# Two decoder layers on one core: the lanes' rounds without a release by SyncE, the gate product once, and new orders of work

## The chip, the cores and the metric

The kernel runs on one core of a Trainium2 chip. The metric is the time of one execution on the device in microseconds (us), as the median of several runs. The core's engines work side by side and wait for each other through semaphores: PE (TensorE, matrix products; PEld is its weight load), DVE (VectorE), ACT (ScalarE), POOL (GpSimd) and SP (SyncE, which issues most DMAs).

## The reference, cut to what matters

There are 32 batches of 112 tokens with 256 features, and a context of 375 tokens for each batch.

```python
x = x + L0_attn(layernorm(x), ...)        # 16 heads of 16, 4 key heads
x = x + L0_xattn(layernorm(x), ctx, ctx, ...)   # 16 heads of 64, causal, so only ctx[0:112] counts
x = x + L0_ffn(layernorm(x), ...)         # 1024 hidden, exact gelu, and a product made from the tokens themselves
x = x + L1_attn(layernorm(x), ...)        # 8 query heads, latent keys and values
x = x + L1_xattn(layernorm(x), ctx, mask, ...)  # 16 heads over 375 masked context tokens
x = x + L1_ffn(layernorm(x), ...)         # below
```

The last line is a mixture of experts. Its gate is taken from the mean over a batch's tokens; the two best of four encoder layers are run for each batch:

```python
gate_logits = x.mean(axis=1) @ gate_w.T + gate_b
_, top_idx = jax.lax.top_k(gate_logits, K)          # K = 2 of 4
gate_weights = jax.nn.softmax(gate_logits, axis=-1)
```

## The kernel before

The kernel has three passes over the batches. Pass 1 (lines 245 to 773) makes the two attentions of layer 0, pass 2 (775 to 1365) the feed-forward part of layer 0, the two attentions of layer 1, the last layer norm and the gate's logits, and pass 3 (from 1369) routes and runs the experts on 64 items. Rows go from pass to pass through DRAM (`xmid`).

In the first two passes there are four lanes, 0 to 3, and each has eight batches, one after the other; one batch of a lane is a round. Each lane has its own tiles, its own PSUM banks and its own set of semaphores. Lanes 0 and 1 are a pair, 2 and 3 another: their score products are interleaved, and the pairs are half a round apart. What an engine does for one batch is a generator, `batch(s, rd)`, cut into pieces by `yield`. A string of digits for each engine and pass, as `ORDER["pe2"]`, says whose next piece comes next: a digit is a lane, and 4 is a piece of the weights' preparation. So the order of work on each engine is written out by hand, and only semaphores order the engines among each other.

Names of the pieces of pass 2, for one lane s, in their order. On PE: tpXN (transpose the normalised rows), gram (small products), hid0, ctT (transpose the context), hid1, sec0, g2sec1, yff (the feed-forward part), KT0, KT1, V01 (keys and values of the context), tpA, laP, sc0, sc1, PFt, spV, woa (latent attention), tpB, yq, S0 to S7 (score products, for the row maxima), mxT, st0a, st0b, st0c, sp0, st1a, st1b, st1c, sp1 (scores again, transposed, and their product with the values, in two steps), OSt, ONt, yo (output product), gate1 (the ones-product, L1103) and gate2 (the gate product, L1108). On ACT: XT, ctT (copies), h0, h1 (Gelu, L1145), G2, CT2, KT0, KT1, V01, XTA, QL (copies), exA (Exp, L1170), PFt, V2OT, XTB, mxT, e0, e1, e2 (Exp, L1190), os0, e3, e4, e5 (Exp), os1, OT, xbar (L1201) and lrow (L1204). DVE makes layer norms (L1223 to L1229: statistics, aggregate, variance, then the normalised rows XN), maxima, masks and sums; POOL makes the inverse roots (L1349). "2.h0" is piece h0 of lane 2.

At the end of a round of pass 2, DVE normalises the lane's rows into XN (L1229). SP stores the rows to `out` (L866) and XN to `xmid` (L867). PE multiplies XN by a column of ones (gate1), ACT copies the result (xbar), PE multiplies that by the gate's weights (gate2), ACT copies the four logits (lrow), and SP stores them (L870). Then SP waits until all three stores and the next batch's loads have landed, clears the lane's semaphores and releases it:

```python
t.wait(x_out[s], 48)
if more:
    t.wait(x_in[s], 32)
t.wait(m_in[s], 16)
sp.sem_clear(slot_range[s]).then_inc(go[s], 1)      # L876; in pass 1 L338
```

Each engine begins a round by `wait_ge(go[s], ...)`, and `Tally` counts from zero what it has to wait for within the round.

Of the kernel before, what the change touches and what calls it, by code (L numbers as in the profile page):

```python
# [40 lines left out]
def offsets(parts):  # L41
    at, out = 0, {}
    for name, w in parts:
# [16 lines left out]
    "act1": ("321323232323211032033023212010320132013010012103103213023123032020312033123301320212120120013213"  # L60
            "320132201312031021301001210310321302312303202031203312330132021212012001321332013220131203102130"
            "100121031032130231230320203120331233013202121201200132133201322013120310213010012103103213023123"
            "032020312033123301320212120120013213320132201312031021301001210310321302312303202031203312330132"
            "021212012001321332013220131203102130100121031032130231230320203120331233013202121201200132133201"
            "322013120310213010012103103213023123032020312033123301320212120120013213320132201312031021301001"
            "21031032130231230320201201010111"),
    "act2": ("323322301222332323223233001120130120132300213100101101001120312323232323232323201012301201303120"
            "130101012233201320120133232032123233001120130120132300213100101101001120312323232323232323201012"
            "301201303120130101012233201320120133232032123233001120130120132300213100101101001120312323232323"
            "232323201012301201303120130101012233201320120133232032123233001120130120132300213100101101001120"  # L70
            "312323232323232323201012301201303120130101012233201320120133232032123233001120130120132300213100"
            "101101001120312323232323232323201012301201303120130101012233201320120133232032123233001120130120"
            "132300213100101101001120312323232323232323201012301201303120130101012233201320120133232032123233"
            "001120130120132300213100101101001120312323232323232323201012301201303120130101012233201320120133"
            "232032123233001120130120132300213100101101001120312323232323232323201012301201303101010101010101"),
    "act3": ("321032130210321032313213210231033222330302212103210032312313010023213302212310310310202121032100"
            "323123130100232133022123103103102021210321003231231301002321330221231031031020212103210032312313"
            "010023213302212310310310202121032100323123130100232133022123103103102021210321003231231301002321"
            "330221231031031020212103210032312313010023213302212310310310202121032100323123130100232133022123"
            "103103102021210321003231231301002321330221231031031020212103210032312313010023213302212310310310"  # L80
            "202121032100323123130100232133022123103103102021210321003231231301002321330221231031031020212103"
            "210032312313010023213302212310310310202121032100323123130100232133022123103103212020130211003231"
            "23130100223130321202101010110100"),
    "dve1": ("321433221332232324010011300132203021332230301321203201021310030210123133013023323223122102002011"
            "001103113221301233223030132120320102131003021012313301302332322312210200201100110311322130123322"
            "303013212032010213100302101231330130233232231221020020110011031132213012332230301321203201021310"
            "030210123133013023323223122102002011001103113221301233223030132120320102131003021012313301302332"
            "322312210200201100110311322130123322303013212032010213100302101231330130233232231221020020110011"
            "031132213012332230301321203201021310030210123133013023323223122102002011001103113221301233223030"
            "1321203201021310030210123101021011"),  # L90
    "dve2": ("332233220011001122332323230101223323230231230231023123230201310101010101010101201232332233223301"
            "010122030311002113232301012233232302312302310231232302013101010101010101012012323322332233010101"
            "220303110021132323010122332323023123023102312323020131010101010101010120123233223322330101012203"
            "031100211323230101223323230231230231023123230201310101010101010101201232332233223301010122030311"
            "002113232301012233232302312302310231232302013101010101010101012012323322332233010101220303110021"
            "132323010122332323023123023102312323020131010101010101010120123233223322330101012203031100211323"
            "230101223323230231230231023123230201310101010101010101201232332233223301010122030311002113232301"
            "0122332323023123023102312323020131010101010101010120123233010101"),
    "dve3": ("321032103232101032133302223332120110203232321310201303310122203130132021121000323232131020130331"
# [5 lines left out]
            "0122203130132022111030203232131020103310321220103130221011001100"),  # L105
    "pe1": ("321432344233223232344244444114414444402301023001010332230213320123013320302201210301310132001202"
            "313130120320332331232301320122021201200100123112301101331322031230122301332030220121030131013200"
            "120231313012032033233123230132012202120120010012311230110133132203123012230133203022012103013101"
            "320012023131301203203323312323013201220212012001001231123011013313220312301223013320302201210301"
            "310132001202313130120320332331232301320122021201200100123112301101331322031230122301332030220121"  # L110
            "030131013200120231313012032033233123230132012202120120010012311230110133132203123012230133203022"
            "012103013101320012023131301203203323312323013201220212012001001231123011013313220312301223013320"
            "302201210301310132001202313130120320332331232301320122021201200100123112301101331322031230122301"
            "3320302201210301310132001202313130120202101010111"),
# [39 lines left out]
class Tally:  # L154


    def __init__(self, eng):
        self.eng, self.seen = eng, {}
# [35 lines left out]
def build(nc, x, ctx, mask, wa, ca, ra, up, we, re_, gb, kc, kb, rtc, out, xmid, lg, mrow, sel, nb=B):  # L194
    with ExitStack() as es:
# [49 lines left out]
        with ExitStack() as phase:  # L245
# [51 lines left out]
            def _(sp):  # L297
# [21 lines left out]
                def batch(s, rd):  # L319
# [16 lines left out]
                    if more:  # L336
                        t.wait(x_in[s], 32)
# [4 lines left out]
                for s in LANES:  # L342
                    sp.wait_ge(go[s], quarter + 1)
# [1595 lines left out]
```

## Time and profile before

| | us |
|---|---|
| median of 3 runs | 3395.06 (3390.43 to 3395.11) |
| the profiled execution | 3394.1 |
| its span, first to last instruction | 3392.5 |
| pass 1, steady rounds | 22 to 923 |
| pass 2 | 924 to 2316 |
| pass 3 | 2316 to 3392 |

The span is the time from the first to the last instruction in one profiled execution; 1.6 us lie around it. The stages are read from the timeline. A row of the profile names an engine, a line of the kernel, an operation, and its output and inputs as out<-in; where an engine sat idle before an instruction, the row says for how long and what ended it ("<-").

### The profile page before, as it was taken

The page shows a single profiled execution, that of the slowest core. Times are in us where ns is not written, and L with a number is a line of the kernel's source. Part 1 is how long each engine was busy: PE and PEld are TensorE (multiplying, and loading weights), DVE is VectorE, ACT ScalarE, POOL GpSimd, SP SyncE. Part 2 cuts the span into 40 slices and gives each one's busy share as a digit, 9 for nine tenths or more (in the row PEclk, how much of TensorE's full clock was granted, in tenths as well). Part 3 has the DMA queues.
Part 4 walks back from the last instruction along what each step waited for, and adds up shares of the span by engine and source line. Part 5 has one row for each costly group of instructions (what it writes and reads, how often), then busy time and mean ns, then how long its engine had stood idle before and what let it go on. Part 6 is the DMA issues. An engine that isn't in the chain of part 4 may idle for free. (4 is left out here: it accounts for less than half of the span.)

```text
span 3392.5 us, 82037 instructions
## 1 busy us (share of the span) xinstructions
PE 3061.4 (90%) x31511; PEld 2440.0 (72%) x31511; DVE 2051.5 (60%) x6892; ACT 1899.9 (56%) x6467; POOL 398.3 (12%) x457
## 2 busy tenths in 40 slices
PE   6999999999797979798979797975999989999997
PEld 5777777777675757575757575754888878878886
DVE  4666667666546464646464646453677766667775
ACT  2665556655544444444545454543677767677775
POOL 2112211122000000010101010100111111111111
PEclk8999999999898989898989898986999999999999
DMA  3000000000110101010101010005011022020100
GB/s 116 16 16 15 12 13 15 16 14 19 33 51 9 33 9 32 9 32 9 33 8 33 8 33 8 10 7 193 18 18 18 16 60 59 17 62 14 18 15 9
DMA packets 63966, 95.74 MB, mean 28 GB/s; under 512 B 7218, under 2 KB 59010, under 8 KB 62034
## 3 DMA queue, kind: packets, MB, share of 16 engines
q1 hardware_dynamic: 55202, 82.74, 7.7%
q0 software_dynamic: 8368, 7.70, 1.9%
q8 instruction: 250, 4.10, 0.5%
q14 instruction: 146, 1.20, 0.1%
HBM read 72.04 MB, written 18.37 MB: 27 GB/s over the span
## 5 line engine op out<-in xcount | busy, mean ns | idle before, releaser
L1551 PE MATMUL bps<-BXT,Bwexp 128*128 128x112 f32 x3072 | 378.6, 280 | 5.1 <-ACT BXT L1681 2.7
L1551 PEld LDWEIGHTS bps<-BXT,Bwexp 128*128 128x128 f32 x3072 | 366.5, 196 | 19.3 <-ACT BXT L1681 6.1
L1664 ACT ACTIVATE BPT<-bps,Blow 112x112 f32<-112x112 f32 x1024 | 350.1, 437 | 15.3 <-DVE Blow L1781 15.3
L1315 DVE CUSTOM_DVE_ANT_0 PON<-pps,PMR 112x375 f32<-112x375 f32 x512 | 251.3, 544 | 136.4 <-PE pps L1055 136.1
L1664 ACT ACTIVATION_READ_ACCUMULATOR BPT<-bps,Blow 112x1 f32 x1024 | 275.5, 290 | 0.0
L1190 ACT ACTIVATE PPT<-pps,mcol 125x896 f32<-125x896 f32 x192 | 183.0, 1004 | 161.1 <-PE pps L1076 161.1
L762 POOL TENSOR_TENSOR rstd<-var,nhalf 112x1 f32<-112x1 f32 (+1 forms) x96 | 154.8, 1615 | 715.3 <-DVE var L659 503.6
L1629 PE MATMUL bps<-Bwexp,BPT 128*112 128x256 f32 x1024 | 238.4, 381 | 0.0
L1349 POOL TENSOR_TENSOR Prstd<-Pvar,nhalf 112x1 f32<-112x1 f32 x128 | 72.7, 568 | 1237.9 <-DVE Pvar L1225 1237.1
L1629 PEld LDWEIGHTS bps<-Bwexp,BPT 128*112 128x112 f32 x1024 | 173.8, 176 | 41.6 <-ACT BPT L1688 4.6
L583 ACT ACTIVATE PT<-PT,low 112x112 f32<-112x112 f32 x512 | 190.8, 377 | 16.1 <-DVE low L737 16.0
L1055 PE MATMUL pps<-PKT,PQM 32*112 32x375 f32 x1024 | 128.4, 572 | 76.2 <-DVE Pmx L1315 67.6
L1688 ACT ACTIVATE BPT<-bps,Bwexp 128x112 f32<-128x112 f32 x512 | 137.8, 428 | 65.4 <-PE bps L1551 65.4
L1830 POOL TENSOR_TENSOR Brstd<-Bvar,nhalf 112x1 f32<-112x1 f32 x128 | 88.4, 691 | 723.6 <-DVE Bvar L1751 723.6
L1780 DVE TENSOR_REDUCE Bmx<-bps 112x8 f32<-112x896 f32 x128 | 138.6, 1083 | 9.4 <-PE bps L1585 9.1
L1785 DVE TENSOR_TENSOR BPT<-BPT,Brec 112x896 f32<-112x896 f32 x128 | 139.8, 1092 | 4.4
L1598 PE MATMUL bps<-const,BPT 112*112 112x112 f32 x1024 | 119.5, 266 | 24.5 <-ACT BPT L1664 19.7
L402 PEld LDWEIGHTS ps<-CT,wa_sb 128*128 128x128 f32 x1024 | 125.2, 196 | 15.8 <-issue 4.7
L1598 PEld LDWEIGHTS bps<-const,BPT 112*112 112x112 f32 x1024 | 104.1, 137 | 41.3 <-issue 31.9
L1670 ACT ACTIVATE BPT<-bps 112x896 f32<-112x896 f32 x128 | 118.0, 950 | 20.2 <-PE bps L1598 19.1
L402 PE MATMUL ps<-CT,wa_sb 128*128 128x112 f32 x1024 | 128.4, 280 | 0.0
L915 PE MATMUL pps<-PXT,Pwa_sb 128*128 128x112 f32 x1024 | 127.5, 278 | 0.0
(306 smaller groups left out, 6927.0 us busy)
## 6 DMA issues: line engine op xcount, KB each, us to landing
Bwexp<-in_we SPq DMA_DIRECT2D x7, 2311.0 KB, 24.0
PCX<-in_ctx SPq DMA_DIRECT2D x24, 375.0 KB
out<-BY POOLq DMA_DIRECT2D x64, 112.0 KB, 3.0
BXIN<-xmid SPq DMA_DIRECT2D x61, 112.0 KB, 2.0
Bwexp<-in_we SPq DMA_DIRECT2D x7, 770.0 KB, 5.5
Brexp<-in_re SPq DMA_DIRECT2D x7, 672.0 KB, 10.7
XIN<-in_x SPq DMA_DIRECT2D x32, 112.0 KB
CX<-in_ctx SPq DMA_DIRECT2D x32, 112.0 KB
```

What stands on the lines that cost most here:

```text
L402: m = mm(bk[:, j * T:(j + 1) * T], wt[:, c, m2 * 128:(m2 + 1) * 128], rhs[:, c, :], start=(c == 0), stop=(c == C2 - 1))
L583: m = A(PT[s][:, h, :], PT[s][:, h, :], ACT.Exp, bias=low[s][:, h:h + 1], accum_out=sums[s][:, h:h + 1])
L762: g.tensor_tensor(rstd[s][:, 0:n], var[s][:, 0:n], nhalf[0:T, 0:n], ALU.pow).then_inc(rstd_ready[s], 1)
L1190: A(PT[s][0:KP, k, :, :].rearrange("p (i v) q -> p i (v q)", i=2), PS[s][0:KP, :, 0:QW], ACT.Exp, bias=mcol[:, k, bass.ds(rd + s * quarter ...
L1315: m = v.tensor_tensor_reduce(out=ON[s][0:T, i * LC:(i + 1) * LC], in0=bank[s][i][0:T, 0:LC], in1=MR[s][:, :], scale=1.0, scalar=-3.0e38, o ...
L1551: m = mm(o[:, j * T:(j + 1) * T], wt[:, c, n0 + j * 128:n0 + (j + 1) * 128], rhs[:, c, :], start=(c == 0), stop=(c == 1))
L1598: m = transpose(bank[s][i][0:T, v * T:(v + 1) * T], PT[s][0:T, 8 * c + 4 * i + v, :], ident[0:T, 0:T])
L1629: m = mm(b0[0:T, 0:D], HT[s][:, mt, :], W(s, "l2", FT)[:, mt, :], start=(mt == 0), stop=(mt == FT - 1))
L1664: m = A(PT[s][0:T, h, :], bank[s][i][0:T, v * T:(v + 1) * T], ACT.Exp, scale=0.25, bias=low[s][:, h:h + 1], accum_out=sums[s][:, h:h + 1])
L1688: m = A(HT[s][:, mt, :], bank[s][g][:, j * T:(j + 1) * T], ACT.Relu, bias=wc(s, "b1")[:, mt:mt + 1])
L1780: chained(v.tensor_reduce(mx[s][:, eight], PS[s][0:T, :, 0:QW].rearrange("p i (v k) -> p i v k", v=4), AX_X, ALU.max))
L1785: v.tensor_tensor(PT[s][0:T, eight, :], PT[s][0:T, eight, :], rec[s][:, eight].unsqueeze(2).to_broadcast((T, 8, T)), ALU.mult).then_inc(so ...
```

## The change

Four things are changed, in passes 1 and 2 above all.

- The semaphores of a lane are no longer cleared between rounds. `Tally` starts from rd times what a round adds to each semaphore. Only round 0 waits for `go`; in later rounds DVE (in pass 1 PE too) waits for `x_in`, the loaded rows. SP clears once, at the end of the pass.
- The last normalise of a round writes to a tile of its own, XO, and `xmid` is stored from there. In pass 2 the addition `X = XIN + fb2` moves behind the normalised context, where it waits for the stores of the round before.
- The ones-product and ACT's copy stay for each batch; the copy goes into a column of one shared tile. One product with the gate's weights for all 32 batches stands at the end of the pass, and one addition by DVE writes the logits. The pieces gate2 and lrow, the DMA of the logits and one step of the routing are gone.
- All strings but one of `ORDER` are new. In pass 3 little is different: one pair of neighbours is swapped in each round, and the first and last rounds are arranged anew.

The strings of pass 2, read as pieces, from 0.st0b of one round of lanes 0 and 1 to the first KT0 of lane 2's next, on PE before:

```
0.st0b 1.st0b 3.yo 2.gate2 0.st0c 1.st0c 3.gate1 0.sp0 3.gate2 1.sp0 2.tpXN 0.st1a 1.st1a 2.gram 3.tpXN 0.st1b
1.st1b 3.gram 2.hid0 0.st1c 1.st1c 3.hid0 0.sp1 1.sp1 0.OSt 2.ctT 1.OSt 3.ctT 0.ONt 2.hid1 1.ONt 2.sec0
3.hid1 0.yo 1.yo 3.sec0 2.g2sec1 0.gate1 1.gate1 2.yff 0.gate2 1.gate2 3.g2sec1 3.yff 2.KT0
```

and after:

```
0.st0b 1.st0b 2.tpXN 3.yo 0.st0c 1.st0c 2.gram 3.gate1 0.sp0 1.sp0 2.hid0 0.st1a 1.st1a 3.tpXN 2.ctT 2.hid1
3.gram 0.st1b 1.st1b 2.sec0 2.g2sec1 0.st1c 1.st1c 2.yff 3.hid0 0.sp1 1.sp1 3.ctT 0.OSt 1.OSt 3.hid1 3.sec0
0.ONt 1.ONt 3.g2sec1 3.yff 0.yo 1.yo 2.KT0
```

ACT's Gelu and Exp pieces in the same stretch and the rest of a round, before and after:

```
before: 2.h0 3.h0 2.h1 3.h1 0.h0 1.h0 2.exA 0.h1 1.h1 3.exA 0.exA 1.exA 2.e0 3.e0 ... 2.e5 3.e5 0.e0 1.e0 ... 0.e5 1.e5
after:  2.h0 2.h1 0.e4 1.e4 0.e5 1.e5 3.h0 3.h1 0.h0 2.exA 0.h1 3.exA 1.h0 1.h1 0.exA 1.exA 2.e0 3.e0 ... 2.e5 3.e5 0.e0 1.e0 ... 0.e3 1.e3
```

At the start of pass 2 the new string of PE has 0.tpXN ahead of 3.hid1; the string of pass 1 begins with six pieces of preparation (4) between the first pieces of lanes 2 and 3 and has six in a row later, ahead of the first pieces of lanes 0 and 1.

The diff, cut (the strings are left out, and the first lines of a round are shown for PE in pass 1: DVE's in both passes wait for `x_in` in the same way ahead of the layer norm, and ACT, POOL and pass 2's PE only lose the wait for `go`). The parts after the first are, in order: SP, PE and DVE in pass 1, and SP, PE, ACT and DVE in pass 2:

```diff
 class Tally:
-    def __init__(self, eng):
-        self.eng, self.seen = eng, {}
+    def __init__(self, eng, rd=0, each=None):
+        self.eng, self.seen = eng, {num: rd * n for num, n in each.items()} if each else {}
@@ -325,6 +329,7 @@
+                        sp.wait_ge(x_out[s], 16 * rd)
                         sp.dma_start(next_x[s][:, :], xmid[s * quarter, :, :]).then_inc(weights_late, 16)
...
-                    t.wait(x_out[s], 16)
-                    if more:
-                        t.wait(x_in[s], 32)
-                    sp.sem_clear(lane_range[s]).then_inc(go[s], 1)
+                    if not more:
+                        t.wait(x_out[s], 16)
+                        sp.sem_clear(lane_range[s]).then_inc(go[s], 1)
@@ -408,8 +412,11 @@
-                    pe.wait_ge(go[s], rd + 1)
-                    pe.nop().then_inc(started[s], 1)
+                    if rd == 0:
+                        pe.wait_ge(go[s], 1)
+                        pe.nop().then_inc(started[s], 1)
+                    else:
+                        pe.wait_ge(x_in[s], 32 * rd)
                     transposes(b0, CX[s], C2).then_inc(tp_psum[s], 1)
@@ -709,6 +720,8 @@
                     t.wait(y_psum[s])
+                    if rd:
+                        dve.wait_ge(x_out[s], 16 * rd)
                     chained(v.tensor_tensor(X[s][:, :], XIN[s][:, :], b1[0:T, 0:D], ALU.add))
@@ -864,19 +883,12 @@
-                    sp.dma_start(xmid[bass.ds(b, 1), :, :].rearrange("a t d -> (a t) d"), XN[s][:, :]).then_inc(x_out[s], 16)
-                    yield
-                    t.wait(gate_ready[s], 2)
-                    sp.dma_start(lgt[bass.ds(rd + s * quarter, 1), :], lrow[s][:, :]).then_inc(x_out[s], 16)
-                    yield
-                    t.wait(x_out[s], 48)
-                    if more:
-                        t.wait(x_in[s], 32)
-                    t.wait(m_in[s], 16)
+                    sp.dma_start(xmid[bass.ds(b, 1), :, :].rearrange("a t d -> (a t) d"), XO[s][:, :]).then_inc(x_out[s], 16)
+                run_order(sp, ORDER["sp2"], batch, quarter)
+                sp.wait_ge(all_prepared, 4)
+                for s in LANES:
+                    sp.wait_ge(x_out[s], 32 * quarter)
                     sp.sem_clear(slot_range[s]).then_inc(go[s], 1)
@@ -1100,16 +1113,14 @@
-                        m = mm(b0[:, c:c + 1], XN[s][:, c * 128:(c + 1) * 128], const[0:T, KC["ones"][0]:KC["ones"][1]], start=True, stop=True)
-                    m.then_inc(gate_psum[s], 1)
-                    yield
-                    t.wait(gate_ready[s])
-                    for c in range(C2):
-                        m = mm(b1[0:1, 0:E], xbar[s][:, c:c + 1], gate[:, c, :], start=(c == 0), stop=(c == 1))
+                        m = mm(b1[:, c:c + 1], XO[s][:, c * 128:(c + 1) * 128], const[0:T, KC["ones"][0]:KC["ones"][1]], start=True, stop=True)
                     m.then_inc(gate_psum[s], 1)
                 run_order(pe, ORDER["pe2"], batch, quarter)
                 for s in LANES:
-                    pe.wait_ge(go[s], base + quarter)
+                    pe.wait_ge(gate_ready[s], quarter)
+                for c in range(C2):
+                    m = mm(bank[0][0][0:B, 0:E], xbar[:, c, :], gate[:, c, :], start=(c == 0), stop=(c == 1))
+                m.then_inc(prep, 1)
@@ -1198,20 +1210,15 @@
-                    A(xbar[s][:, :], b0[:, 0:C2], ACT.Copy, scale=1.0 / T).then_inc(gate_ready[s], 1)
-                    yield
-                    t.wait(gate_psum[s])
-                    A(lrow[s][:, :], b1[0:1, 0:E], ACT.Copy).then_inc(gate_ready[s], 1)
+                    A(xbar[:, :, rd + s * quarter], b1[:, 0:C2], ACT.Copy, scale=1.0 / T).then_inc(gate_ready[s], 1)
@@ -1224,25 +1231,25 @@
                     normalise(XIN)
-                    if rd == 0:
-                        dve.wait_ge(row_loaded, 2 + 16)
-                    v.tensor_tensor(X[s][:, :], XIN[s][:, :], fb2, ALU.add).then_inc(vec_done[s], 1)
...
                         v.tensor_scalar(CX[s][:, k, :], CX[s][:, k, :], cmv[s][:, k, 0:1], crstd[s][:, k:k + 1],
                                         ALU.subtract, ALU.mult).then_inc(cn_ready[s], 1)
-                    yield
+                    if rd == 0:
+                        dve.wait_ge(row_loaded, 2 + 16)
+                    else:
+                        dve.wait_ge(x_out[s], 32 * rd)
+                    v.tensor_tensor(X[s][:, :], XIN[s][:, :], fb2, ALU.add).then_inc(vec_done[s], 1)
+                    yield
+                    t.wait(vec_done[s])
...
-                    normalise(X)
+                    normalise(X, XO)
                 run_order(dve, ORDER["dve2"], batch, quarter)
-                for s in LANES:
-                    dve.wait_ge(go[s], base + quarter)
+                dve.wait_ge(prep, 4)
+                dve.wait_ge(loaded, 8 * 16)
+                v.tensor_tensor(lgt[:, :], bank[0][0][0:B, 0:E], gbt[:, :], ALU.add).then_inc(all_prepared, 1)
```

## Rows read from the trace of the kernel before

**Rows 1.** The page, busy time of each engine and its share of the span.

```profile
PE 3061.4 (90%) x31511; PEld 2440.0 (72%) x31511; DVE 2051.5 (60%) x6892; ACT 1899.9 (56%) x6467; POOL 398.3 (12%) x457
```

**Rows 2.** Windows: length, busy us of PE, PEld, DVE, ACT, POOL, granted clock, DMA share, GB/s.

```profile
567.20:674.92 107.72, 104.46 (x960) 82.07 (x961) 71.89 (x269) 65.22 (x206) 19.41 (x12) 1.00 0.05 14
1436.22:1606.00 169.78, 152.44 (x1712) 113.10 (x1700) 91.00 (x368) 77.24 (x204) 12.79 (x20) 0.92 0.07 20
1436.00:1527.00 91.00, 89.83 (x906) 70.98 (x900) 41.98 (x160) 45.53 (x128) 10.59 (x16) 1.00 0.12 34
1527.00:1590.00 63.00, 49.79 (x665) 33.47 (x668) 41.85 (x181) 25.30 (x63) 1.10 (x2) 0.84 0.01 2
1428.00:1435.00 7.00, 6.34 (x72) 4.43 (x72) 1.52 (x5) 3.09 (x8) 0.55 (x1) 0.55 0.06 17
1428.41:1473.22 44.81, 43.32 (x584) 34.38 (x585) 17.37 (x59) 21.28 (x51) 5.19 (x8) 0.93 0.08 22
```

**Rows 3.** Waits of PE from 1100 to 2100 us: in total, times, longest.

```profile
PE pps L1055 <- DVE Pmx L1315: 49.2, 45, 2.8
PE pps L1070 <- ACT PPT L1190: 12.4, 20, 1.1
```

**Rows 4.** Timeline around the rounds' border of lanes 2 and 3: start, length.

```profile
1426.21 0.41 DVE L1229 TENSOR_SCALAR PXN<-PX,Pmv,Prstd 112x256 f32<-112x256 f32 x1
...
1427.02 0.56 SPq L867 DMA_DIRECT2D xmid<-PXN  x1
...
1428.41 0.68 PE L1070 MATMUL pps<-PMXT,msel 32*125 32x112 bf16 x16 [1.13 <-ACT PPT L1190]
...
1432.60 0.24 PE L1108 MATMUL pps<-Pwz_sb,Pxbar 128*1 128x4 f32 x4
...
1436.22 0.43 DVE L1223 BATCH_NORM_STATS2 Pst<-upx 112x6 f32<-112x256 f32 x1 [1.15 <-SPq L876]
...
1437.96 0.40 DVE L1229 TENSOR_SCALAR PXN<-upx,Pmv,Prstd 112x256 f32<-112x256 f32 x1
...
1438.41 0.41 PE L894 MATMUL pps<-const,PXN 112*128 112x112 f32 x2
```

**Rows 5.** Waits in the whole span.

```profile
DVE Pst L1223 <- SPq L876: 17.6, 19, 1.6
...
DVE st L657 <- SPq L338: 14.8, 7, 2.1
```

**Rows 6.** ACT's groups in the whole span, and its timeline at 1498 us.

```profile
L1190 ACT ACTIVATE PPT<-pps,mcol 125x896 f32<-125x896 f32 x192 | 183.0, 1004 | 161.1 <-PE pps L1076 161.1
...
L1145 ACT ACTIVATE PPT<-pps,ca_sb 128x112 f32<-128x112 f32 x256 | 68.5, 378 | 15.9 <-PE pps L919 15.7
...
L1145 ACT ACT_TABLE_LOAD x16 | 20.5, 1283 | 0.3
L1170 ACT ACT_TABLE_LOAD x16 | 20.5, 1283 | 0.3
...
1498.21 1.28 ACT L1170 ACT_TABLE_LOAD   x1
1499.51 0.39 ACT L1170 ACTIVATE PPT<-PPT,Pneg 112x112 f32<-112x112 f32 x1
```

**Rows 7.** Waits of PE in pass 1, from 200 to 800 us.

```profile
PE ps L396 <- DVE ON L708: 7.6, 11, 0.7
PE ps L482 <- ACT OT L540: 7.4, 11, 0.9
```

**Rows 8.** Waits of PE from 20 to 110 us.

```profile
PE ps L396 <- DVEq L645: 2.1, 1, 2.1
```

**Rows 9.** Timeline at the beginning of pass 2.

```profile
947.34 1.94 PE L915 MATMUL pps<-PXT,Pwa_sb 128*128 128x112 f32 x16
...
948.80 0.40 DVE L1229 TENSOR_SCALAR PXN<-upx,Pmv,Prstd 112x256 f32<-112x256 f32 x1
```

**Rows 10.** Timeline at the end of pass 2.

```profile
2316.07 0.12 DVE L1702 MEMSET Bitems<- 1x68 int32 x1 [4.47 <-PEq L776]
```

More of the change, by code:

```diff
@@ L319, in batch @@
                 def batch(s, rd):
-                    t = Tally(sp)
+                    t = Tally(sp, rd, each[s])
                     yield
@@ L390, in batch @@
                 def batch(s, rd):
-                    t = tallies[s] = Tally(pe)
+                    t = tallies[s] = Tally(pe, rd, each[s])
                     b0, b1 = bank[s]
@@ L532, in batch @@
                 def batch(s, rd):
-                    t = Tally(act)
+                    t = Tally(act, rd, each[s])
                     b0, b1 = bank[s]
@@ L647, in batch @@
                 def batch(s, rd):
-                    t = Tally(dve)
+                    t = Tally(dve, rd, each[s])
                     b0, b1 = bank[s]
@@ L757, in batch @@
                 def batch(s, rd):
-                    t = Tally(pool)
+                    t = Tally(pool, rd, each[s])
                     def inverse_root(n):
@@ L790, in build @@
             slot_range = [span_of(q) for q in slot_list]
+            per_round = dict(x_in=32, m_in=16, x_out=32, xn_ready=4, tp_psum=4, tp_ready=5, g_psum=2, g_ready=3, ct_psum=2, ct_ready=2,
+                             h_psum=2, h_ready=2, y_psum=3, var_ready=5, rstd_ready=5, cn_ready=3, kv_psum=4, kv_read=4, la_psum=3,
+                             la_ready=3, s_psum=10, mx_ready=10, mt_psum=1, small_ready=2, st_psum=7, p_ready=7, o_psum=1, on_ready=2,
+                             sp_psum=3, sp_ready=2, gate_psum=1, gate_ready=1, vec_done=23)
+            each = [{slot_list[s][names.index(n)].num: k for n, k in per_round.items()} for s in LANES]
             added = sem("added")
@@ L888, in batch @@
                 def batch(s, rd):
-                    t = tallies[s] = Tally(pe)
+                    t = tallies[s] = Tally(pe, rd, each[s])
                     b0, b1 = bank[s]
@@ L1119, in batch @@
                 def batch(s, rd):
-                    t = Tally(act)
+                    t = Tally(act, rd, each[s])
                     b0, b1 = bank[s]
@@ L1213, in batch @@
                 def batch(s, rd):
-                    t = Tally(dve)
+                    t = Tally(dve, rd, each[s])
                     b0, b1 = bank[s]
@@ L1233, in residual @@
                         chained(v.tensor_tensor(X[s][:, :], X[s][:, :], bk[0:T, 0:D], ALU.add))
-                    dve.wait_ge(go[s], rd + base)
-                    dve.nop().then_inc(started[s], 1)
+                    if rd == 0:
+                        dve.wait_ge(go[s], base)
+                        dve.nop().then_inc(started[s], 1)
+                    else:
+                        dve.wait_ge(x_in[s], 32 * rd)
                     layernorm(XIN)
@@ L1344, in batch @@
                 def batch(s, rd):
-                    t = Tally(pool)
+                    t = Tally(pool, rd, each[s])
                     def inverse_root():
```

238 lines of the change are left out of this document (121 added, 117 removed).

## Prediction

> **What bounds the kernel now.** The page's first part comes first: PE is busy for 90% of the span, ACT for 56% [rows 1]. That is an average, so the stretches come next. A steady round of pass 1 lasts 107.72 us with PE busy for 104.46 at clock 1.00: at most 3.26 us can be won there. A round of pass 2 lasts 169.78 us with PE busy for 152.44 at clock 0.92, and it has two halves. From 1436 to 1527 us PE works 89.83 of 91.00 us at clock 1.00; from 1527 to 1590 it works 49.79 of 63.00 us at clock 0.84 [rows 2]. The waits name what fills the second half: PE waits in L1055 for the row maxima of DVE (49.2 us in 1000 us, six rounds) and in L1070 for the exponentials of ACT (12.4 us) [rows 3]. These are the score pieces S0 to S7 and st; in the new strings they stand in the same sequence, so their waits should stay.
>
> Next question: does anything wait for the release? The last pieces of a round and the first of the next are told apart by the timeline [rows 4]. Lane 2 normalises its last rows at 1426.21 us; the stores go out; the ones-product is read, the gate product (L1108) runs at 1432.60 between other PE work; SP clears; DVE may begin the next round at 1436.22, 1.15 us of its own idle time; the new XN is ready at 1437.96+0.40 = 1438.36, and PE takes it at 1438.41. So 1438.41−1426.21 = 12.2 us lie between the two rounds of lane 2. DVE waited for SP's clear in 19 places of pass 2, 17.6 us in all, and in 7 of pass 1, 14.8 us [rows 5]; among PE's waits SP's clear doesn't appear. But PE had little else to do: from 1428 to 1435 us its granted clock was 0.55, after the 1.13 us of idle time before 1428.41 [rows 2, 4]. For lanes 0 and 1 the same release falls into the 91 us where PE is full [rows 2], so nothing is late there.
>
> **The price of the release, at most.** Between 1428.41 (0.st0b, the point where both orders have done the same) and 1473.22 us (2.KT0) PE is busy for 43.32 of 44.81 us: 1.49 us idle. The 6.34 us at clock 0.55 would take 6.34×0.55 = 3.5 at 1.00, so 2.85 us are lost to the clock; with the 1.13 ahead of it a handoff costs 1.49+2.85+1.13 = 5.5 us [rows 2, 4]. There are seven, so 38 us are the most that pass 2 can get from this place.
>
> **What the new order makes of it.** Releasing earlier, lane 2 has its XN some 2.5 us after the last normalise (begin, aggregate, POOL's power, normalise: 1436.22 to 1438.36 without the wait before it is 2.14, and a semaphore each side), about 1428.7. I laid the new sequence of PE down from 1428.41 with durations of the same pieces in the round of before. The work of the stretch alone is 44.81−1.49−2.85 = 40.5 us, less four gate products (0.24 the longest; with their weight loads some 0.3 each, estimate): 39.3. But the new pieces hang on ACT now. 2.h0 and 2.h1 stand between the exponentials of the pair (0, 1): ACT's string per pair goes from h0, h0, h1, h1 to 2.h0 2.h1, 0.e4 1.e4 0.e5 1.e5, 3.h0 3.h1, 0.h0, 2.exA, 0.h1, 3.exA, 1.h0 1.h1, 0.exA. From 0.e2 to 1.os1 ACT has eight exponentials of 1.004 us and eight gelu instructions of 0.38, which with two table loads of 1.283, the copies and so on make about 16.5 us, while PE has about 20 [rows 6]; PE must wait in short pieces for whichever comes last. The walk gives 0.9 us at 2.hid1, whose context copy stands behind 0.e3 on ACT, and 2.4 us over the st and sp pieces: 3.3 us. So 2.KT0 begins at 1428.41+39.3+3.3 = 1471.0 instead of 1473.22, 2.2 us earlier; two ones-products of lanes 0 and 1 (taken at 0.4 each, an estimate from the 0.24 us of a gate product, which has as many matmuls but less weight to load) are still to come, and half of one load (0.6) where 2.exA and 0.h1 alternate later. 2.2−0.8−0.6 = 0.8 us for each of seven handoffs: −6 us (range −3 to +2 a round: −21 to +14).
>
> **The table loads themselves.** Gelu stands for L1145, Exp for L1170 and L1190; each change between them along ACT's string has had a load. There are 16+16 = 32 in pass 2 [rows 6], four a round, and counting changes in the old string gives 32. In the new string the same count gives 60: eight a round from the second on, 28 more, 28×1.283 = 35.9 us of ACT. A load that begins at 1498.21 ends at 1499.49, and the exponential behind it begins at 1499.51 [rows 6]: 1.3 us is the price. ACT's idle time of that half (45.53 busy of 91 [rows 2]) covers the most of it; the part that I let through is in the sum above (0.6 and some of the 3.3).
> The Trainium skill ("ScalarE: Activation LUTs", what a table load costs) speaks against this change more loudly: it gives about 1283 ns for the load and about 1380 ns of drain, 2.66 us for each switch. By that, 28 switches would take 75 us of ACT, and a kernel with all of them on the path 3384.5+75 = 3459 us. The trace agrees on the first number, and the 0.02 us between load and exponential leave no room for the second, so I give that 1 in 100, inside D.
>
> **The gate product.** Before, each batch had a two-step product on PE, a copy of four numbers on ACT, inside its idle time, and a DMA; now one product at the end. PE's part is in the 39.3 above. Were ACT's idle time gone, the copy's removal would win at most 32 times the 0.38 us of a gelu, 12 us; with half of its time idle I take nothing.
>
> **The counting semaphores.** The new waits for loaded rows (x_in, on DVE and in pass 1 on PE) ask for what SP asked for before its clear, one engine fewer between; behind the waiting layer norm on DVE stand the other lanes' score pieces, for which PE waits. The rows are asked for in the round before, so I take 0; were they late, it would be a wait such as those for SP now, 1.6 us at the longest [rows 5], 7×1.6 = 11 us for one lane.
>
> **The stored rows.** Writing XO in place of XN has the same shape and place, so it costs nothing. The addition of fb2 moves behind the normalised context on DVE and waits for the store of the round before: that store was issued at 1427.02 [rows 4], and the addition stands tens of us later, when DVE is busy for less than half (41.98 of 91 us [rows 2]). Were it on the path, it would be 0.42 us a batch, 13 us in all. Queued behind it on DVE are only pieces of the next products.
>
> **Pass 1.** PE's waits are for ON (7.6 us in 600) and for the copy OT (7.4) [rows 7], 1.4 and 1.3 us of the 3.26 a round; no wait there is SP's. The new string puts other lanes' pieces ahead of ONt and o0, whose inputs are then ready. I take 1.0 of 2.7 back in each of eight rounds: −8 us. Bounds: all 3.26, −26; and a new order that waits as much again elsewhere, +7.
> **Beginnings and ends.** The string of pass 1 begins with six foldings and has six more in a row later; there is 2.1 us of waiting for the last of them now [rows 8], and the lanes (0, 1) begin after them: +2.5 (0 to +6). In pass 2, 0.tpXN now stands ahead of 3.hid1; PE comes there at 947.34, while XN is normalised from 948.80 for 0.40 [rows 9]: 949.2−947.34 = +1.9, taken as +2. At its end, DVE is idle for 4.47 us before the first routing instruction [rows 10], while the ones- and gate products, the gate DMA and two clears follow each other; now the ones-product, one gate product, one addition and four clears do, without a DMA of the logits: −1 (−3 to +1). Pass 3 has one neighbouring swap a round, where PE has no gap: 0 (−3 to +3).
>
> **Sum.** +2.5−8+2−6−1+0 = −10.5 us. On the profiled execution's 3394.1 us (span 3392.5 and 1.6 around it) that is 3383.6; the median of the runs is 1 us above it: **3384.5**.
>
> **Rivals.**
> A, the likeliest: as summed, a small gain because only the gaps of the handoffs are open: 3362 to 3388. Chance 0.42.
> B: the release lies on pair (2, 3)'s own cycle, the walk's new waits are too pessimistic, and the clock stays up through the handoff. Then the −6 becomes −38: 3352. For it: clock 0.55 and a 12.2 us handoff [rows 2, 4]; against it: PE has 43.32 of 44.81 us of work there. Chance 0.10.
> C: the waits only change places; what the handoff gives, the loads and the beginnings take back: within 6.8 us of 3395, which is 0.2% and what a measurement of this kernel can tell from no change. For it: the 89.83 of 91 us. Chance 0.25.
> D, the other side: ACT's table loads come onto PE's path, in the place between 2.h1 and 0.e4 where both engines are nearly full. Every load there that PE waits for costs 1.283 us. Eight of 28 on the path eat the whole gain of 10.5; from (10.5+6.8)/1.283 = 14 of 28 the kernel is measurably slower; with all, 3384.5+35.9 = 3420. For it: L1070 already waits for L1190 in 20 places [rows 3]; against it: these waits are 12.4/20 = 0.6 us on average, and ACT is idle half of the time. Chance 0.23.
>
> **Numbers.** Forecast 3384.5. The range leaves out the most of B and the upper half of D: 3358 to 3410. Faster by over 0.2% is A and B, with nothing of A inside the bound: 0.52; within: 0.25; slower: 0.23. A alone would be 3362 to 3388.
>
> **What the profile after would show.** The waits for SP's clear are gone from DVE; 2.5 to 4 us, not 12.2, lie between lane 2's rounds; no gate product or gate DMA per batch; 61 table loads in all. Under A a round of pass 2 takes 168 to 170 us and pass 1's 106 to 107.5; the stretch of clock 0.55 is gone or shorter. B shows rounds of 164 to 165 us. D shows rounds over 171 us, and PE's waits for L1145, L1170 and L1190 up by 15 us and more in 1000. The prediction is wrong if the score half changes its length (its pieces keep their sequence, but their neighbours don't), or if pass 1's waits for ON and OT go elsewhere undiminished.

## The result and the profile after

The changed kernel takes 3379.34 us (median of 5 runs, 3374.73 to 3381.32) beside 3395.06 us for the kernel before (median of 5): a ratio of 0.9955, 95% interval 0.9942 to 0.9969. It is faster. 3384.5 us were forecast, with a range from 3358 to 3410; the gain is 15.7 us where 10.5 were summed. Its profiled execution has a span of 3379.8 us, 12.7 less than before. Lines of the kernel after are some 4 to 13 higher than before: L1223 and L1229 are now L1230 and L1236, L1055 is L1068, L1070 is L1083, L1022 is L1035, L915 is L927, L1145, L1170 and L1190 are L1157, L1182 and L1202.

The total came out right and its pieces wrong. The table shows what the two traces say when the same places are compared in both, as the difference after less before; each trace is of one execution. "Rest of round 0" goes from the first KT0 to the first 0.st0b, "seven rounds" from there to the eighth 0.st0b.

| stretch | forecast, us | by the two profiles, us |
|---|---|---|
| pass 1, beginning and eight rounds | +2.5−8 = −5.5 | −11.7 |
| pass 2, its beginning up to the first KT0 | +2 | +0.4 |
| pass 2, rest of round 0 | 0 | +2.1 |
| pass 2, seven rounds | −6 | +3.1 |
| pass 2, end | −1 | −0.5 |
| pass 3 | 0 | −6.1 |
| sum | −10.5 | −12.7 |

How far one execution stands for the kernel can be read from a second trace of the changed kernel, of its second set of runs (below). There the seven rounds of pass 2 take 1191.2 us together, in place of 1194.3; the kernel before took 1191.2. The end of pass 2 takes 39.1 us there, 36.7 in the first trace and 37.3 before. So +3.1 and −0.5 lie within what two executions differ by, but the −6 of the rounds is in neither. Pass 1 with the beginning of pass 2 gave 11.3 us in the first trace and 8.4 in the second.

The handoff looks as it was drawn. The timeline of the kernel after, at the place of [rows 4], first DVE and then PE:

```profile
1417.11 0.41 DVE L1236 TENSOR_SCALAR PXO<-PX,Pmv,Prstd 112x256 f32<-112x256 f32 x1
1417.44 0.42 DVE L1230 BATCH_NORM_STATS2 Pst<-upx 112x6 f32<-112x256 f32 x1
...
1419.16 0.40 DVE L1236 TENSOR_SCALAR PXN<-upx,Pmv,Prstd 112x256 f32<-112x256 f32 x1
...
1421.53 0.63 PE L906 MATMUL pps<-const,PXN 112*128 112x112 f32 x2
...
1435.26 2.04 PE L927 MATMUL pps<-PXT,Pwa_sb 128*128 128x112 f32 x16 [0.82 <-ACT PCT L1150]
```

DVE begins the next round at once, and lane 2's first piece runs on PE 4.4 us after the last normalise, where it was 12.2. The 0.82 us at 2.hid1 are there too (0.9 was expected), behind the context copy of ACT. But the stretch at the lower clock is as it was: 7 us at 0.55, as from 1428 to 1435 us before [rows 2].

```profile
1418.00:1425.00 7.00, 5.87 (x64) 4.31 (x67) 2.94 (x13) 3.87 (x8) 1.41 (x2) 0.55 0.18 47
```

The same round in three windows, from 0.st0b to 2.KT0, from there to 0.sc1 and from there to the next 0.st0b. The columns are as in [rows 2]. Kernel before:

```profile
1428.41:1473.22 44.81, 43.32 (x584) 34.38 (x585) 17.37 (x59) 21.28 (x51) 5.19 (x8) 0.93 0.08 22
1473.22:1536.83 63.61, 63.22 (x490) 49.26 (x489) 31.53 (x128) 30.27 (x88) 5.94 (x9) 1.00 0.11 35
1536.83:1598.90 62.07, 46.40 (x645) 29.91 (x646) 42.09 (x183) 26.49 (x66) 1.65 (x3) 0.83 0.02 5
```

and after:

```profile
1419.31:1462.16 42.85, 42.03 (x560) 33.13 (x561) 13.54 (x48) 23.33 (x49) 3.67 (x6) 0.93 0.08 23
1462.16:1526.81 64.65, 64.15 (x497) 50.14 (x496) 32.71 (x133) 32.51 (x91) 6.84 (x11) 1.00 0.12 34
1526.81:1590.07 63.26, 46.63 (x646) 30.15 (x646) 43.87 (x190) 26.82 (x67) 2.20 (x4) 0.83 0.01 4
```

So the handoff gives back 44.81−42.85 = 1.96 us (2.2 in the walk), the middle takes 1.04 again, for two ones-products and ACT's loads (0.8+0.6 were set down), and the score half, for which nothing was set down, takes 1.19 here and 1.35 on the average of seven rounds (442.3 us in all, 432.9 before). The rest of round 0 (+2.1) has the same middle and score half in it. The score half is where PE waits; its waits from 1100 to 2100 us, with total, times and longest, beside [rows 3]:

```profile
PE pps L1068 <- DVE Pmx L1328: 41.5, 36, 2.8
PE pps L1035 <- DVE PPT L1303: 15.8, 12, 2.5
PE pps L1083 <- ACT PPT L1202: 12.8, 18, 1.1
```

The wait of L1035 for DVE's normalised probabilities was 7.8 us in 6 places before. DVE's string says why: before it reads "0.smA 2.S4 3.S4 1.smA" (smA sums and normalises the latent attention), after "2.S4 0.smA 3.S4 1.smA", so lane 0's probabilities come behind two row maxima of lane 2 (0.47 us each from start to start).

The granted clock has a part in it too. Of the kernels with Gelu, four traces have all seven score halves at clock 0.83 to 0.84: the halves take 63.2 us on average with the new strings of pass 2 (the changed kernel, also with the old strings of pass 3) and 62.5 and 62.4 with the old ones (pass 2's alone put back, and all). At a like clock the new order costs 0.7 us. The rest of the 1.35 is there because four of the seven halves of the kernel before ran at 0.89.

ACT has 60 table loads in pass 2, as counted from its string, and one in pass 1; before, there were 32 in pass 2 [rows 6]. ACT's groups of the kernel after:

```profile
L1157 ACT ACT_TABLE_LOAD x30 | 38.5, 1283 | 0.5
L1182 ACT ACT_TABLE_LOAD x23 | 29.5, 1283 | 0.4
L1202 ACT ACT_TABLE_LOAD x7 | 9.0, 1283 | 0.1
```

Pass 1: a window of one round, and PE's waits from 200 to 800 us, where [rows 7] had 7.6 and 7.4 us:

```profile
449.80:556.40 106.60, 104.30 (x962) 81.77 (x962) 71.65 (x269) 65.71 (x204) 19.32 (x12) 1.00 0.05 14
```

```profile
PE ps L400 <- DVE ON L719: 5.6, 11, 0.7
PE ps L489 <- ACT OT L547: 2.9, 6, 0.5
PE ps L463 <- ACT PT L570: 2.0, 5, 0.4
```

### The profile page after: what moved, and what is told of

Same layout as the page of the kernel before. It is cut to its first block and busy times, and to the rows that moved or that the text cites. A ratio compares the mean times of both kernels' runs of the same rounds, so it can differ in the third digit from the quotient of the medians.

```text
span 3379.8 us, 81462 instructions
## 1 busy us (share of the span) xinstructions
PE 3066.6 (91%) x31387; PEld 2439.9 (72%) x31387; DVE 2044.4 (60%) x6892; ACT 1934.5 (57%) x6463; POOL 397.0 (12%) x457
## 5 line engine op out<-in xcount | busy, mean ns | idle before, releaser
L1202 ACT ACTIVATE PPT<-pps,mcol 125x896 f32<-125x896 f32 x192 | 183.8, 1004 | 189.6 <-PE pps L1089 189.5
L1068 PE MATMUL pps<-PKT,PQM 32*112 32x375 f32 x1024 | 132.1, 587 | 64.5 <-DVE Pmx L1328 55.8
L1240 DVE TENSOR_TENSOR PX<-PX,pps 112x256 f32<-112x256 f32 x96 | 40.0, 417 | 177.1 <-PE pps L977 93.4
L747 DVE CUSTOM_DVE_ANT_0 PT<-ps,constb 112x112 f32<-112x112 f32 x512 | 104.5, 270 | 61.8 <-PE ps L509 61.7
L927 PE MATMUL pps<-PXT,Pwa_sb 128*128 128x112 f32 x1024 | 128.6, 279 | 5.7 <-ACT PCT L1150 5.7
```

Source lines behind the costliest of these rows:

```text
L1068: m = mm(bank[k][i][0:T, 0:LC], QM[k][g, c, v, :], KT[k][g, c, :], start=True, stop=True)
L1202: A(PT[s][0:KP, k, :, :].rearrange("p (i v) q -> p i (v q)", i=2), PS[s][0:KP, :, 0:QW], ACT.Exp, bias=mcol[:, k, bass.ds(rd + s * quarter ...
```

## The experiments

All medians are read as ratios to the kernel before on the same chip, whose own median moved between 3390.6 and 3395.1 us from one set of runs to the next. The ratios are those on record, with their 95% intervals; the quotient of the two medians differs from them by up to 0.0013. Windows and waits are of one execution of each kernel. The changed kernel itself had 0.9955 in its first set and 0.9969 (0.9957 to 0.9981) beside the last three runs.

**Where the gain sits: old strings in one pass at a time, then in all.** The strings of pass 1, of pass 2 (less the removed pieces), of pass 3, and all of them were put back, and the rest of the change stayed.

```diff
-    "pe1": (new string), "act1": ..., "dve1": ..., "sp1": ..., "pool1": ...
+    "pe1": (string of before), "act1": ..., "dve1": ..., "sp1": ..., "pool1": ...
```

Pass 1's:

> The changed kernel with all five strings of pass 1 as they were before; the semaphores still count on and SP releases nothing between rounds. Theory: the 10 to 12 us that pass 1 gained come from the new strings alone, since PE never waited for SP there; the gain goes, rounds take 107.7 us again and the whole is about 3389 us. Rival: they come from the missing release (DVE's 14.8 us of waiting for it); then pass 1 stays at about 106.3 us a round and the whole at 3379 us.

3391.94 us, 1.001 (0.9996 to 1.0024). A round takes what it took before, and the theory holds: pass 1's gain is its strings', and the missing release alone gives nothing. Its window:

```profile
453.90:561.50 107.60, 104.44 (x965) 82.11 (x962) 71.82 (x268) 65.07 (x205) 19.40 (x12) 1.00 0.05 14
```

Pass 2's:

> The changed kernel with the strings of pass 2 as they were before, less the removed pieces (the gate product, its copy, the stores of the logits, the clears). Theory: without a release the old strings lose only the gate products (some 0.3 us each, four a round) and the wait at the handoff: rounds of 168.5 to 169.5 us, 32 table loads in pass 2, no late XN at the pass's beginning; the whole some 8 to 14 us under the changed kernel, 3365 to 3371 us. Rival: the new strings are what fills the handoff; with the old ones rounds are 170.2 us as before and the whole is 3377 us or more.

3382.18 us, 0.9971 (0.9957 to 0.9986): the theory falls, and the rival holds. Rounds of 171.0 us on average (170.2 before, 170.6 with the new strings) say that in pass 2 neither the missing release nor the missing gate products shorten a round under the old order. The rival's reason holds as well: handoffs take 44.85 us on average, 44.73 before and 42.78 with the new strings, so it is the new strings that gain there; the middle and the score half take it back. And 1.2 us for four gate products were an overestimate: in handoffs at clock 0.93 PE is busy for 43.1 us here and for 43.3 before.

Pass 3's:

> The changed kernel with the strings of pass 3 as they were before. Theory: the 6 us that pass 3 gained in the two profiles come from its strings (first rounds some 3 us, one swap a round some 0.1 to 0.3 each); they go, and the whole is about 3385 us. Rival: they come from elsewhere (the state in which pass 2 leaves the engines, or where the weight DMAs fall), and the whole stays at about 3379 us.

3384.24 us, 0.9972 (0.9958 to 0.9985). From the first stored item of pass 3 to the 51st of 64 its profile has 800.7 us, the changed kernel's 795.6, the one before 801.1. So the strings of pass 3 give some 5 us, as the theory said. The medians alone could not tell (0.9972 beside 0.9955 and 0.9969), but all traces divide this way: 793.0 to 796.7 us in the nine with the new strings of pass 3, 800.2 to 801.1 in the four with the old. The stores of the first and fifth item, with the new strings and with the old:

```profile
2390.88 0.89 POOL L1854 DMA_DIRECT2D out<-BY  x1 [2.58 <-DVE BY L1825]
2448.38 0.84 POOL L1854 DMA_DIRECT2D out<-BY  x1 [2.94 <-DVE BY L1825]
...
2392.22 0.89 POOL L1854 DMA_DIRECT2D out<-BY  x1 [2.58 <-DVE BY L1825]
2451.50 0.84 POOL L1854 DMA_DIRECT2D out<-BY  x1 [2.94 <-DVE BY L1825]
```

57.5 us in place of 59.3: the first rounds give 1.8 us there, in every trace. After that a round of four items takes 61.7 us in place of 61.9 at clock 1.00, which is the swap's 0.2. The first item comes 80.2 to 84.9 us after the first routing instruction with the new strings and 79.2 to 83.7 with the old, so no gain shows ahead of it.

All of them:

> The changed kernel with all strings as before, less the removed pieces: the counting semaphores, the own tile and the one gate product without any new order. Theory: the gain is the strings' (pass 1 and pass 3); the semaphores by themselves are worth nothing that can be measured: 3390 to 3397 us, ratio 0.998 to 1.002. Rival: the missing release is worth a part that the runs with one pass's old strings hid, and the whole is 3386 us or less.

3394.8 us, 1.0008 (0.9996 to 1.002). The theory holds: the counting semaphores, the own tile and the one gate product are worth nothing by themselves, though DVE's waits for SP's clear, 17.6 and 14.8 us before [rows 5], are gone from this trace. The whole gain is the orders', of pass 1 and pass 3 by the table above. Whether the new order of pass 1 needs the missing release was not run: no kernel had the new strings and the release. Pass 3 gains by its order with a release: it clears and releases its lanes between rounds in both kernels.

**DVE's neighbours.**

```diff
 DVE, pass 2, in each round:
-    3.S3 1.mxA 2.S4 0.smA 3.S4 1.smA 2.S5
+    3.S3 1.mxA 0.smA 2.S4 3.S4 1.smA 2.S5
```

This run was the first on record; the later expectations call it the first run.

> The changed kernel with one pair of neighbours of DVE's string in pass 2 put back in each round: 0.smA (sums and normalises the latent attention of lane 0) ahead of 2.S4 (row maxima), as before the change. Theory 1: that swap makes lane 0's probabilities some 1.1 us late, PE waits for them in the score half (2.45 us against 1.29+0.22), and this is why pass 2 gained nothing; put back, a round of pass 2 takes 169.4 to 169.6 us in place of 170.6, and the whole some 8 us less than the changed kernel, about 3371 us. Rival: the wait only moves to the row maxima of lane 2, which now come later; rounds stay at 170.6 us and the whole at about 3379 us.

3366.85 us, 0.9933 (0.9913 to 0.9953). The place is right. Against the changed kernel's 0.9955 and 0.9969 the gain is 7 to 12 us, where 8 were expected; its slowest execution (3370.5 us) is faster than the fastest of the changed kernel (3374.7), though on another chip. The traced execution is the fastest of six (3359.17 us); its rounds take 168.0 us on average, 2.6 less, where 1.1 were expected. In its sums PE's waits seem only to move, as the rival has it:

```profile
PE pps L1068 <- DVE Pmx L1328: 53.1, 48, 2.8
...
PE pps L1035 <- DVE PPT L1303: 10.0, 12, 1.7
```

5.8 us less at L1035, 11.6 more at L1068 in the same 1000 us. But PE ran there at different clocks, and where it works faster it waits longer for the others. At a like clock the theory's microsecond of waiting is there: two score halves of this run are at 0.83 and 0.84, one of them the first line below, with PE idle for 62.58−46.97 = 15.6 us, where the changed kernel has 63.26−46.63 = 16.6. On the wall that is 0.6 us (62.6 in place of 63.2). The rest of the 2.6 is granted clock, in the handoff and in the score half:

```profile
1689.00:1751.58 62.58, 46.97 (x645) 30.27 (x646) 43.84 (x190) 26.75 (x67) 2.19 (x4) 0.83 0.02 5
...
1414.95:1455.83 40.88, 39.19 (x560) 31.14 (x561) 13.55 (x48) 23.29 (x49) 3.66 (x6) 1.00 0.09 25
1520.46:1582.81 62.35, 45.31 (x644) 29.41 (x645) 43.85 (x190) 26.75 (x67) 2.19 (x4) 0.89 0.02 5
```

The handoff with the same pieces takes 40.88 us at clock 1.00 and 42.85 at 0.93; the score half 62.35 at 0.89 and 63.26 at 0.83.

**Is that the swap's doing, or chance?** The same edit in rounds 0 to 3 only, and the changed kernel once more.

> As the first run, but DVE's neighbours put back in rounds 0 to 3 only; 4 to 7 are those of the changed kernel. In the first run PE's waiting in the score half stayed as long (16.5 against 16.6 us a round) and most of the 2.6 us a round came out as time at the lower clock. Theory: the late probabilities of lane 0 are what brings that on, round by round; rounds 0 to 3 take 167 to 169 us with their handoffs at 41 to 41.6 us, rounds 4 to 7 take 170.5 us with handoffs at 42.8; the whole about 3372 us. Rival: the lower clock is a matter of how an execution happens to run; then rounds of both kinds stand in both halves.

> The changed kernel itself once more, beside the other two. Theory: its clock is the same in every execution, seven handoffs at 42.6 to 42.9 us and rounds of 170.3 to 171.2 us, 3376 to 3382 us. Rival of chance: some handoffs at 41 us and rounds of 167 to 168 us.

3375.11 us, 0.995 (0.9931 to 0.9969), and 3378.91 us, 0.9969. In the first, the seven handoffs take 42.8, 41.9, 40.9, 40.9, 41.6, 42.8 and 42.6 us: the first four follow a round with the edit. Three of these four are short, and so is the fifth, which follows a round without it; the score half of round 4, also without the edit, was the shortest of all (58.9 us). In the changed kernel run again, five handoffs take 42.8 to 42.9 us, the first 41.7 and the last 40.9, so both occur in it:

```profile
1420.96:1463.84 42.88, 42.06 (x560) 33.14 (x561) 13.55 (x48) 23.34 (x49) 3.66 (x6) 0.93 0.09 23
2104.58:2145.46 40.88, 39.19 (x560) 31.14 (x561) 13.53 (x48) 23.33 (x49) 3.66 (x6) 1.00 0.06 13
```

Neither theory holds alone: the edit makes the low clock rarer, but rounds of both kinds stand in both halves. In the kept traces of kernels with these same handoff pieces (the changed kernel twice, with the old strings of pass 1 and of pass 3, and this edit in all rounds and in half of them), 26 of 31 handoffs behind a round with the swap have clock 0.93, and 1 of 11 behind a round without it. What tips it in a given round is open.

**The table loads.** Tanh in the place of Gelu takes them all away, in both kernels.

```diff
-                            m = A(HT[s][:, mt, :], ..., ACT.Gelu, bias=...)
+                            m = A(HT[s][:, mt, :], ..., ACT.Tanh, bias=...)
```

> The changed kernel with Tanh in the place of Gelu (the feed-forward part of layer 0 then computes another function; Tanh and Exp stand in pass 1 behind one table load, so pass 2 needs none). It takes away all 60 table loads and moves nothing. Theory: ACT's idle time hides nearly all of them; rounds of pass 2 with the same lost clock keep 170.6 us within 0.5, and the whole is 3374 to 3380 us. Rival: loads stand on PE's path, 2 or more of 8 a round; rounds shorten by 2.5 us or more to 168 us and the whole is about 3360 us.

> The kernel before with Tanh in the place of Gelu (the feed-forward part computes another function): takes away its 32 table loads. Both theories expect 0 to 3 us less than 3393 us, since its four loads a round stand in the stretch where ACT is idle half of the time; a gain of over 10 us would say that loads cost on the path in either order.

After: 3366.61 us, 0.993 (0.9908 to 0.9951). Before: 3392.08 us, 1.0005 (0.999 to 1.002). So the 32 loads of before cost nothing that the medians can tell, and the 60 of after cost 8 to 13 us (0.993 against 0.9955 and 0.9969), between the two theories. The middle of a round is the place; the first two windows of the same round, and the middle of the kernel before with Tanh:

```profile
1419.30:1461.85 42.55, 41.74 (x560) 32.92 (x561) 13.53 (x48) 19.48 (x46) 3.67 (x6) 0.93 0.11 24
1461.85:1525.46 63.61, 63.41 (x497) 50.27 (x496) 32.79 (x133) 26.22 (x86) 6.84 (x11) 1.00 0.12 35
...
1470.83:1534.00 63.17, 62.97 (x491) 49.35 (x489) 31.66 (x128) 26.29 (x85) 5.92 (x9) 1.00 0.11 35
```

63.61 us in place of 64.65 is 1.04 a round, 8 us in eight rounds; what there may be beyond lies in the clock of the handoffs (1.95 us lost to it on average, 2.94 with the loads, as PE's busy time times what the clock lacks of 1.00). Of eight loads a round, 10.3 us, PE sees one us. Before, the middle takes 63.61 us with its four loads and 63.17 without. So with no load in either kernel the middle after is 0.44 us longer (63.61 and 63.17), which is the two ones-products; the other 0.60 of the 1.04 are the added loads. 0.8 and 0.6 were set down.

**The wait at 2.hid1.** The context's transposes and their copy were put earlier, from the second round on.

```diff
 PE:
-    2.hid0 0.st1a 1.st1a 3.tpXN 2.ctT 2.hid1
+    2.hid0 2.ctT 0.st1a 1.st1a 3.tpXN 2.hid1
 ACT:
-    1.os0 0.e3 2.ctT 1.e3
+    1.os0 2.ctT 0.e3 1.e3
```

> The changed kernel with 2.ctT put ahead of 0.st1a on PE and ahead of 0.e3 on ACT from the second round on, and nothing else: DVE's neighbours stay as changed. Theory: PE's 0.82 us of waiting at 2.hid1 go; handoffs take 42.0 us, the whole some 6 us less than the changed kernel, 3373 us. Rival: the wait moves to 0.st1b or the lower clock takes it back; 42.8 us and 3379 us.

3364.58 us, 0.9928 (0.9904 to 0.9953), 14.3 us under the changed kernel's 3378.91 on the same chip: more than twice the 6 us expected. The 0.82 us are gone, and with them a part of the low clock, in all seven handoffs alike and in six of the seven score halves:

```profile
1414.69:1455.27 40.58, 40.45 (x560) 32.21 (x561) 13.54 (x48) 23.40 (x49) 3.66 (x6) 0.96 0.09 25
1519.91:1581.93 62.02, 44.49 (x645) 28.73 (x645) 43.88 (x190) 26.80 (x67) 2.19 (x4) 0.89 0.02 5
```

**Together.** DVE's neighbours, the context copy, and 0.tpXN behind 3.hid1 at the beginning of pass 2.

```diff
 PE, round 0 (beside the two edits above):
-    2.ctT 0.tpXN 3.hid1
+    2.ctT 3.hid1 0.tpXN
```

> The changed kernel with three moves in the strings of pass 2: DVE's neighbours put back as in the first run; 2.ctT put ahead of 0.st1a on PE and ahead of 0.e3 on ACT in every round from the second; 0.tpXN behind 3.hid1 at the pass's beginning. Theory: the 0.82 us that PE waits at 2.hid1 for the context copy go in each of seven rounds, 5 to 6 us beyond the first run, and 0.4 us at the beginning: about 3361 us. Rival: PE then waits as long for the next thing that ACT owes it (0.st1b's exponentials), and the whole stays at 3367 us.

3354.5 us, 0.9895 (0.9875 to 0.9914): faster than the kernel before by 1.05%, more than twice the change's own gain. About 3361 us were expected, or 3367 by the rival. Rounds take 167.2 us on average, PE waits 0.37 us in a handoff.

## Why the prediction was right as a whole and wrong in its parts

**What held.** The bound: PE, with little open at the handoff. Of rival B's 38 us pass 2 got nothing: PE had other work there already, as the 43.32 of 44.81 us said [rows 2], and the stretch at clock 0.55 stayed. The wait at 2.hid1 (0.9, 0.82). The count of the table loads (60), their price on ACT (1.283 us) and that most of them hide; rival D's extreme of 35.9 us did not come. The half load of the middle (0.6 forecast, 0.60 measured). What hung on the price in the Trainium skill can be read again in the kernel after; ACT's timeline between the context copy and the exponentials:

```profile
1435.98 0.37 ACT L1137 ACTIVATE PXT<-pps 128x224 f32<-128x224 f32 x1
1436.37 1.28 ACT L1157 ACT_TABLE_LOAD   x1
1437.67 2.07 ACT L1157 ACTIVATE PPT<-pps,ca_sb 128x112 f32<-128x112 f32 x8
```

The Trainium skill ("ScalarE: Activation LUTs", what a table load costs) adds about 1380 ns of drain to the load's 1283 ns; here the load begins 0.02 us after the copy before it, ends at 1437.65, and the Gelu begins 0.02 us later, so by this trace a switch costs the load alone.

In pass 1 it held that the gain comes from the order and not from the release, and that a round gives 1.0 us.

**Luck in the handoff.** The walk forecast 2.2 us and 1.96 were measured, but not by its sum. It priced PE's work at the full clock (39.3 us) and gave 3.3 us of waiting. Measured are 42.03 us of work at clock 0.93 and 0.82 of waiting. Where the clock stayed up, the work took 39.19 us, as the walk has it, and the waits 1.69. So the clock, put at nothing, cost 2.8 us of work, the waits were 2.5 us too large, and the two errors cancel.

**The step that failed for pass 2** is "These are the score pieces S0 to S7 and st; in the new strings they stand in the same sequence, so their waits should stay". On PE's string they do. On DVE's, one pair of neighbours had changed places, and with it and the clock the score half took 1.35 us more on average; so each of seven rounds came out 0.44 longer in the first trace, and as long as before in the second, where 0.8 less was forecast. The prediction itself had named a score half of another length as a sign that it is wrong. The run on DVE's neighbours shows the place: put back, 0.9933.

**The term that was mis-sized with it** is the clock. The prediction took the 2.85 us that one handoff loses at the lower clock out of its walk, as if the new order filled them, and made a clock that stays up the condition of rival B alone; that it can come and go had no price. The runs show that it falls or not from round to round in the same program, by 2.0 us in the handoff (40.88 against 42.88), and that moves of 1 us go with how often it falls. The run on the context copy gave 14.3 us where 6 were priced, and the traced rounds of the run on DVE's neighbours 2.6 where 1.1 were, for that reason.

**Pass 1** gained 11.7 where 5.5 were summed: its rounds give 1.1 us each (107.72 in [rows 2], 106.60 after; 1.0 forecast), and the beginning, set down as +2.5, came out 1 us earlier at the first stores of the four lanes, on average. Most of the rest is granted clock and no string's: two rounds of before took 109.2 and 109.4 us at clock 0.98, one round after took 108.1. A round of each kind, before and after:

```profile
239.80:349.24 109.44, 106.07 (x964) 83.23 (x964) 71.79 (x268) 65.15 (x205) 19.41 (x12) 0.98 0.05 14
...
556.40:664.53 108.13, 105.84 (x962) 82.80 (x961) 71.64 (x269) 65.71 (x204) 19.32 (x12) 0.98 0.05 14
```

Such a round costs some 1.6 us, and the traces with the old strings of pass 1 have none to four of them, those with the new one or two. So about 2 us of the 11.7 are the luck of these two executions. The six foldings in a row do not delay lanes 0 and 1; they end earlier, and pieces of lanes 2 and 3 stand between them. The wait for them is as long as in [rows 8] but comes at 60.45 in place of 63.35 us:

```profile
60.45 0.61 PE L400 MATMUL ps<-const,CX 112*128 112x112 f32 x2 [2.15 <-DVEq L653]
```

**Pass 2's beginning**, +2 by the wait for lane 0's XN, cost 0.4, because PE came there later than in the walk from [rows 9]. **Its end**, −1, shows −0.5, less than the 2.4 us by which two traces of the changed kernel differ there. **The gate products** at 0.3 us each and the ones-products at 0.4 were too dear (0.3 for four, 0.44 for two). **Pass 3**, set down as 0 (−3 to +3), gave 6.1: the argument that a swap where PE has no gap is worth nothing was wrong (0.2 us a round), and the new first rounds were not priced (1.8 us to the fifth item). How the swap wins its 0.2 is not settled.

So errors of 6 us and more stood on either side of the sum, and that the total came within 5.2 us of the measured one was luck. What it owed to the trace is its sign and its bound.

## What to carry to other kernels

Removing a release between rounds was worth nothing here, where another lane's work already filled the gap; the order of the work decided. When all the strings of a kernel are new, compare every engine's string piece by piece, not only that of the engine that bounds it: one swap on DVE and 28 more table loads on ACT cost PE what the new handoff had won. Where PE runs dense at one place and waits at another, time the same stretch at both clocks before pricing a microsecond there, and compare waits only between stretches at a like clock. And when a forecast agrees, compare its terms too.

## What the runs showed of the hardware

The granted clock, as a mean over one and the same stretch of one program, is 1.00 in some rounds and 0.93 in others of the same execution (40.88 and 42.88 us). At clock 1.00 PE's idle time in it is larger (1.69 against 0.82 us), because ACT, whose times do not change, then holds it up: of the 2.9 us that the lower clock takes from PE's work, 2.0 reach the clock on the wall.
